# Two fp16 convolution layers: which engine prepares the two tile forms, and who evicts the last layer

## The diff under test

ACT normalises all 10 loaded rows of a strip on all partitions, in one fp16 and one fp32 pass, two strips ahead. From these rows both forms are made: DVE copies the first nine rows of both parts into `below`; the partitions from 96 up of `own` then take their rows one line down, the high part by ACT in l1 and by DVE in l3, the low part by POOL in both; DVE rewrites the first 32 partitions of `below`. PSUM is evicted in halves: by DVE with the residual in l1, by ACT with a constant bias in l3, after which DVE corrects the first and last column, and in the first and last strip of four also a row, in place.

```diff
-        exact = [sb(f"exact{k}", [P, GS + 1, W]) for k in range(2)]
-        up_hi = [sb(f"up_hi{k}", [P, (GS + 1) * PW], FP16) for k in range(LB)]
-        up_lo = [sb(f"up_lo{k}", [P, (GS + 1) * PW], FP16) for k in range(LB)]
-        down_hi = [sb(f"down_hi{k}", [P, GS * PW], FP16) for k in range(LB)]
-        down_lo = [sb(f"down_lo{k}", [P, GS * PW], FP16) for k in range(LB)]
+        exact = [sb(f"exact{k}", [P, GS + 2, W]) for k in range(2)]
+        own = [sb(f"own{k}", [P, 2, (GS + 2) * PW], FP16) for k in range(LB)]
+        below = [sb(f"below{k}", [P, 2, (GS + 1) * PW], FP16) for k in range(LB)]
+        own_hi, own_lo = [x[:, 0, :] for x in own], [x[:, 1, :] for x in own]
...
+            def normalise(n, u, at, k, b):
+                act.wait_ge(loaded[k], (at + (M0 + 1)) * 16)
+                act.wait_ge(tile_done[k % 2], u * 2 + (4 * M0 + 3))
+                act.wait_ge(lo_done, n + (N0 + 1))
+                act.sem_inc(act_passed, 1)
+                for out in (inside(own_hi[k]), exact[k % 2][:, :, :]):
+                    nc.scalar.activation(out, raw[k][:, :, :], ACT.Identity, bias=n_bias[:, bass.ds(b, 1)],
+                                         scale=n_scale[:, bass.ds(b, 1)]).then_inc(own_done, 1)
+
+            def row_above(n, k):
+
+                act.wait_ge(copied, n + (N0 + 1))
+                nc.scalar.activation(own_hi[k][3 * C:P, PW:PW + ROWS], below[k][3 * C:P, 0, 0:ROWS], ACT.Identity) \
+                    .then_inc(above_hi, 1)
+
+            def evict(u, k):
+                h = k % 2
+                act.wait_ge(stored[h], (u + 2 * M0) * 16 + 1)
+                for j in range(2):
+                    act.wait_ge(tile_done[h], u * 2 + (4 * M0 + 6 + j))
+                    nc.scalar.activation(res[h][:, j * 1024:(j + 1) * 1024],
+                                         ps[:, h, 2 * j:2 * j + 2, :].rearrange("p j n -> p (j n)"), ACT.Identity,
+                                         bias=size[:, 6:7], scale=size[:, 4:5]).then_inc(taken[h], 1)
+
+            def body(m, last):
+                per = STRIPS // LB
+                b = [B - 1] * 2 if last else [act.snap(m // per), act.snap((m + 1) // per)]
+                for k in range(LB):
+                    if not (last and k >= LB - 2):
+                        n, u, at, k2 = ahead(m, k, 2)
+                        normalise(n, u, at, k2, b[(k + 2) // LB])
+                    if not fused and not (last and k == LB - 1):
+                        n, u, at, k1 = ahead(m, k, 1)
+                        row_above(n, k1)
+                    if fused:
+                        evict(m * 2 + k // 2, k)
+
...
-                    for out in (inside(up_hi[k][:, :]), exact[k % 2][:, :, :]):
-                        for first, last, off in ((0, 3 * C, 1), (3 * C, P, 0)):
-                            ins = nc.scalar.activation(out[first:last, :, :], raw[k][first:last, off:off + GS + 1, :],
-                                                       ACT.Identity, bias=n_bias[first:last, bass.ds(b, 1)],
-                                                       scale=n_scale[first:last, bass.ds(b, 1)])
-                        ins.then_inc(up_done, 1)
...
+            def low(n, k, first=False):
+                pool.wait_ge(own_done, n * 2 + (N0 * 2 + 2))
+                if not first:
+                    pool.wait_ge(above_lo, n + N0)
+                pool.sem_inc(pool_passed, 1)
+                nc.gpsimd.tensor_tensor(inside(own_lo[k]), exact[k % 2][:, :, :], inside(own_hi[k]), ALU.subtract) \
+                    .then_inc(lo_done, 1)
+
+            def row_above(n, k):
+                pool.wait_ge(copied, n + (N0 + 1))
+                pool.sem_inc(pool_passed, 1)
+                nc.gpsimd.tensor_copy(own_lo[k][3 * C:P, PW:PW + ROWS], below[k][3 * C:P, 1, 0:ROWS]) \
+                    .then_inc(above_lo, 1)
+
...
+                    if not (last and k == LB - 1):
+                        n, u, at, k1 = ahead(m, k, 1)
+                        row_above(n, k1)
+                    if not (last and k >= LB - 2):
+                        n, u, at, k2 = ahead(m, k, 2)
+                        low(n, k2)
+
...
+                    pe.wait_ge(below_done, n + (N0 + 1))
+                    if not fused:
+                        pe.wait_ge(above_hi, n + 1)
+                    pe.wait_ge(above_lo, n + (N0 + 1))
+                    pe.wait_ge(taken[h], u * 2 + (M0 * 4 + 1))
...
+                flat_rows = first_last[:, :, :].rearrange("p g w -> p (g w)")
+                link(nc.vector.memset(flat_rows, 0.0))
+                link(nc.vector.tensor_tensor(first_last[:, 0, :], inner[:, 0, :], inner[:, 1, :], ALU.subtract))
+                link(nc.vector.tensor_tensor(first_last[:, 2, :], inner[:, 3, :], inner[:, 1, :], ALU.subtract))
+                link(nc.vector.tensor_copy(size[:, 6:7], inner[:, 1, 1:2]))
+                link(nc.vector.tensor_scalar(edges[:, :], inner[:, 1, 0:W:W - 1], size[:, 6:7], None, ALU.subtract))
...
-            def below(n, k):
-
-                dve.wait_ge(up_done, n * 2 + (N0 * 2 + 1))
-                nc.vector.tensor_copy(down_hi[k][:, :], up_hi[k][:, 0:GS * PW]).then_inc(whole_done, 1)
+            def shift(n, k):
+
+                dve.wait_ge(own_done, n * 2 + (N0 * 2 + 1))
+                nc.vector.tensor_copy(below[k][:, 0, :], own_hi[k][:, 0:(GS + 1) * PW])
                 dve.wait_ge(lo_done, n + (N0 + 3))
-                nc.vector.tensor_copy(down_lo[k][:, :], up_lo[k][:, 0:GS * PW]).then_inc(whole_done, 1)
-                dve.wait_ge(whole_done, n * 2 + (N0 * 2 + 2))
-                for part in (slice(0, C), slice(3 * C, P)):
-                    nc.vector.tensor_copy(down_hi[k][part, :], up_hi[k][part, PW:(GS + 1) * PW])
-                    ins = nc.vector.tensor_copy(down_lo[k][part, :], up_lo[k][part, PW:(GS + 1) * PW])
-                ins.then_inc(pad_ready, 1)
+                nc.vector.tensor_copy(below[k][:, 1, :], own_lo[k][:, 0:(GS + 1) * PW]).then_inc(copied, 1)
+                dve.wait_ge(copied, n + (N0 + 1))
+                if fused:
+                    nc.vector.tensor_copy(own_hi[k][3 * C:P, PW:PW + ROWS], below[k][3 * C:P, 0, 0:ROWS])
+                for part, tile in ((0, own_hi), (1, own_lo)):
+                    ins = nc.vector.tensor_copy(below[k][0:C, part, PW:PW + ROWS], tile[k][0:C, 2 * PW:2 * PW + ROWS])
+                ins.then_inc(below_done, 1)
 
             def finish(n, u, k, m):
 
                 h = k % 2
-                dve.wait_ge(stored[h], (u + 2 * M0) * 16 + 1)
-                odd = m % (STRIPS // LB)
-                for j in range(NT):
-                    dve.wait_ge(tile_done[h], (u + 2 * M0) * NT + (j + 2))
-                    if j == NT - 1:
-                        dve.sem_inc(strip_done, 1)
-                    o = res[h][:, j * 512:(j + 1) * 512]
-                    if fused:
-                        at = odd if (k == 0 and j == 0) else odd + 1 if (k == LB - 1 and j == NT - 1) else 1
-                        add = inner[:, bass.ds(at, 2), :].rearrange("p g w -> p (g w)")
-                    else:
-                        add = raw[k][:, 1 + 2 * j:3 + 2 * j, :].rearrange("p g w -> p (g w)")
-                    nc.vector.scalar_tensor_tensor(o, ps[:, h, j, :], size[:, 4:5], add, ALU.mult, ALU.add) \
-                        .then_inc(res_ready[h], 1)
-                dve.wait_ge(res_ready[h], (u + (2 * M0 + 1)) * NT + 1)
+                if fused:
+                    dve.wait_ge(taken[h], u * 2 + (4 * M0 + 3))
+                    rows = res[h][:, :].rearrange("p (g w) -> p g w", w=W)
+                    ends = rows[:, :, 0:W:W - 1]
+                    ins = nc.vector.tensor_tensor(ends, ends, edges[:, :].unsqueeze(1).to_broadcast([P, GS, 2]), ALU.add)
+                    if k in (0, LB - 1):
+                        ins.then_inc(patched, 1)
+                        dve.wait_ge(patched, m * 2 + (1 if k == 0 else 2))
+                        row = res[h][:, 0:W] if k == 0 else res[h][:, (GS - 1) * W:GS * W]
+                        which = m % (STRIPS // LB) + (0 if k == 0 else 1)
+                        ins = nc.vector.tensor_tensor(
+                            row, row, first_last[:, bass.ds(which, 1), :].rearrange("p g w -> p (g w)"), ALU.add)
+                    ins.then_inc(fixed, 1)
+                    dve.wait_ge(fixed, n + 1)
+                else:
+                    dve.wait_ge(stored[h], (u + 2 * M0) * 16 + 1)
+                    for j in range(2):
+                        dve.wait_ge(tile_done[h], u * 2 + (4 * M0 + 6 + j))
+                        nc.vector.scalar_tensor_tensor(
+                            res[h][:, j * 1024:(j + 1) * 1024], ps[:, h, 2 * j:2 * j + 2, :].rearrange("p j n -> p (j n)"),
+                            size[:, 4:5], raw[k][:, 1 + 4 * j:5 + 4 * j, :].rearrange("p g w -> p (g w)"),
+                            ALU.mult, ALU.add).then_inc(taken[h], 1)
```

(84 more changed lines are left out.)

## The program it belongs to

```python
x = x + _L0_conv_ref(_gn(x), ...)          # tile-normalised 3x3 convolution
x = x + _L1_conv_ref(_gn(x), W, b)         # 3x3 convolution, padding 1, plus bias
x = x + _L2_conv_ref(_gn(x), alpha, w)     # fractional Fourier transform, 1x1 mix
x = x + _L3_conv_ref(_gn(x), ...)          # 1x1 then depthwise 3x3, batch norm, gelu, offsets, grid sample

def _L1_conv_ref(x, W, b):
    out = jax.lax.conv_general_dilated(x, W, window_strides=(1, 1), padding=((1, 1), (1, 1)), ...)
    return out + b[None, :, None, None]
# in _L3_conv_ref
out = jnp.einsum('oi,bihw->bohw', proj_w[:, :, 0, 0], x) + proj_b[None, :, None, None]
h = jax.lax.conv_general_dilated(out, dw_w, window_strides=(1, 1), padding=((1, 1), (1, 1)), feature_group_count=C, ...)
h = h + dw_b[None, :, None, None]
```

## Where the time went without the edit

| what | us |
| --- | --- |
| time, median of 3 runs (11189.98 to 11193.38) | 11190.86 |
| the profiled execution's own time | 11190.47 |
| its span | 11188.7 |
| busy in the span: PE / DVE / ACT / POOL | 9179.1 / 9622.6 / 7692.4 / 4664.2 |
| l1: first and last start of DVE's quarter evictions (512 of them) | 1832.0, 3072.5 |
| l3: first and last start of DVE's quarter evictions (512 of them) | 7933.1, 9175.4 |
| 300 us of l1 (2400 to 2700), busy PE / DVE / ACT / POOL | 251.48 / 288.43 / 282.88 / 136.79 |
| 300 us of l3 (8100 to 8400), busy PE / DVE / ACT / POOL | 251.33 / 288.86 / 284.03 / 136.87 |

### Its profile

How to read it: one execution, slowest core, us unless ns; L and a number is a source line. 1 busy time by engine, 2 the same in 40 slices (tenths; PEclk the granted TensorE clock), 3 DMA queues, 4 the chain that set the end, 5 groups by cost and what they waited for, 6 DMA issues and landing times. The chain is left out here.

```text
span 11188.7 us, 143250 instructions
## 1 busy us (share of the span) xinstructions
PE 9179.1 (82%) x47173; PEld 3890.6 (35%) x47174; DVE 9622.6 (86%) x10911; ACT 7692.4 (69%) x5134; POOL 4664.2 (42%) x1412
## 2 busy tenths in 40 slices
PE   0499996888869999999999999996688876666665
PEld 0133333444424444444444444442344432222222
DVE  8777777999957888888888888886799989999999
ACT  0477776999847777777777777773799975555454
POOL 0377774444412222222222222220344447777777
PEclk9999998999989999999999999997899998888888
DMA  9566665666624666666666666666566668777776
GB/s 376 218 230 229 230 229 189 242 244 240 231 61 114 209 208 209 208 210 208 209 209 209 209 209 209 208 209 234 220 242 240 243 228 283 274 270 277 274 271 228
DMA packets 776602, 2528.63 MB, mean 226 GB/s; under 512 B 62065, under 2 KB 464881, under 8 KB 596209
## 3 DMA queue, kind: packets, MB, share of 16 engines
q1 hardware_dynamic: 776560, 2528.15, 65.9%
HBM read 1579.99 MB, written 947.91 MB: 226 GB/s over the span
## 5 line engine op out<-in xcount | busy, mean ns | idle before, releaser
L1301 PE MATMUL ft_psb<-ft_col_m,ft_zh 128*128 128x512 f16 x8192 | 2436.9, 379 | 0.0
L748 POOL TENSOR_TENSOR l_up_lo<-l_exact,l_up_hi 128x2304 f16<-128x2304 f32 x256 | 1129.9, 4414 | 1738.1 <-ACT l_exact L736 1738.1
L1047 PE MATMUL sp_ps<-sp_h,sp_woff 128*128 128x512 f32 x2048 | 1203.9, 742 | 772.1 <-DVE sp_res L1100 766.3
L1359 POOL CAST ft_xh<-ft_raw 128x2048 f16<-128x2048 f32 x128 | 242.1, 1891 | 3540.3 <-DVE ft_raw L1456 3540.3
L775 PE MATMUL l_ps<-l_up_hi,l_w_hi 128*64 128x512 f16 x3072 | 1193.8, 389 | 444.0 <-DVE l_down_lo L846 442.5
L1301 PE MATMUL ft_psb<-ft_col_m,ft_zl 128*128 128x512 f16 x4096 | 1552.4, 379 | 0.0
L522 PE MATMUL l_ps<-l_pad,l_wt 128*64 128x512 f32 x6144 | 1320.2, 593 | 37.8 <-POOL l_pad L423 37.8
L736 ACT ACTIVATE l_up_hi<-l_raw,l_n_bias,l_n_scale 96x2304 f16<-96x2304 f32 (+1 forms) x512 | 1183.5, 2311 | 193.5 <-DMA l_raw<-x_dram 117.1
L1290 PE MATMUL ft_psa<-ft_row_m,ft_xh 128*128 128x512 f16 x4096 | 1224.6, 381 | 81.0 <-POOL ft_xl L1361 42.7
L1450 DVE SCALAR_TENSOR_TENSOR ft_zl<-ft_psa,ft_zh 128x1024 f16<-128x1024 f32 x512 | 624.4, 1219 | 691.7 <-ACT ft_zh L1371 691.7
L775 PE MATMUL l_ps<-l_down_hi,l_w_hi 128*64 128x512 f16 x3072 | 1194.5, 389 | 0.0
(11 more groups left out here) (259 smaller groups left out, 20609.3 us busy)
## 6 DMA issues: line engine op xcount, KB each, us to landing
l_raw<-x_dram SPq DMA_DIRECT2D x256, 1280.0 KB, 7.3
x_dram<-l_res SPq DMA_DIRECT2D x256, 1024.0 KB, 4.7
ft_pair<-both_dram SPq DMA_DIRECT2D x256, 1024.0 KB, 7.9
l_raw<-in_xr SPq DMA_DIRECT2D x128, 1280.0 KB, 7.2
xs_raw<-in_xr SPq DMA_DIRECT2D x128, 1024.0 KB, 4.8
ft_raw<-x_dram SPq DMA_DIRECT2D x512, 256.0 KB, 8.4
both_dram<-ft_mg SPq DMA_DIRECT2D x512, 256.0 KB, 7.1
both_dram<-ft_an SPq DMA_DIRECT2D x512, 256.0 KB, 3.4
```

Of the source, the lines that this page charges most:

```text
L748: nc.gpsimd.tensor_tensor(inside(up_lo[k][:, :]), exact[k % 2][:, :, :], inside(up_hi[k][:, :]), ALU.subtract).then_inc(lo_done, 1)
L1047: ins = nc.tensor.matmul(ps[:, half, a, j, :], woff[:, a, :], hb[k][:, at:at + 512], start=True, stop=True)
L1301: ins = nc.tensor.matmul(ps_b[:, i % 2, pc, :], z[i][:, wc, im * W + pc * P:im * W + (pc + 1) * P], col_m[:, half, wc, 1 - im:3 - im, :].r ...
L1359: nc.gpsimd.tensor_copy(xh[k][:, :, :, :], raw[k][:, :, :, :]).then_inc(xh_ready, 1)
```

## Measured

The edit cost 3.6% of the run time.

The changed kernel takes 11593.99 us (median of 4 runs, 11589.8 to 11595.38) against 11191.12 us before: a ratio of 1.036, 95% interval 1.0347 to 1.0373. The profiled execution's span is 11593.5 us.

A forecast was written before the change was run, and what follows sets the result against it. The prediction took turns between DVE's fast copies and POOL's operations to bound both convolutions. To 11191.12 us before it added +63 us in l1 and +290 us in l3, and stated 11,520 us, range 11,200 to 11,800.

The forecast's parts named there:

- DVE's fast copies and POOL's operations exclude each other: Both convolutions: POOL's time and DVE's fast copies add up, and the change lengthens POOL's share; slower was given 0.77.
- The second layer's strip: l1: subtraction 4.9, POOL's copy 1.9, nine-row copies 1.57, small copies 1.38, rest 0.45; 10.2 us against 9.71, +63 us.
- one loop: l1: POOL's copy waits for DVE's, the subtraction follows it, and DVE's next copy follows that; together 10.2 us a strip.
- DVE's eviction and statistics hidden behind the subtraction: l1: DVE's eviction and statistics (2.5 us for four) hide behind POOL, so they are not in the 10.2 us.
- hand-offs and the copy of the statistics: l1: the last term of the strip's sum, hand-offs and the statistics copy, 0.45 us of 10.2 us.
- The last layer's strip: l3: 12 us a strip taken on average, +290 us in all.
- strips at 10.9: l3: one more small copy than in l1 makes a strip 10.9 us.
- strips at 13.7 us: l3: strips whose two-SBUF-input corrections wait out a whole subtraction, with the statistics (2.5 us) only after it; 13.7 us.
- The other side: Both convolutions: copies mostly slip past POOL, strips take 8.2 to 8.5 us, about 10,820 us; faster was given 0.2.

## Afterwards

### Why the prediction was right, and where its terms were off

The main cause of the measured +403 us (11191 to 11594 us): in the last convolution layer POOL's subtraction of 4.9 us gets its turn between two of DVE's three small copies (each moves one part's rows on 32 partitions). DVE works in order, so its corrections and 2.5 us of statistics start only when the subtraction is over. The two small copies that rewrite the first 32 partitions of `below` take 7.59 us a strip instead of 1.29, and the strip grew from 9.76 to 12.96 us. The second layer's convolution kept its pace, 9.75 and 9.71 us.

- The forecast was slower, 11,520 us, on the ground that DVE's fast copies and POOL's operations exclude each other. That held. With the first of the three small copies (the high part's row copy into `own`) moved from DVE to ACT in the last layer, the kernel took 11516 us, with DVE's corrections left out 11527 us, with both 11109 us: 485 us saved where the two savings alone add up to 144. Own times of the pieces can't give that; an order that both edits are needed to break does. ACT's eviction, the other suspect, was still there in the run with both.
- The Trainium skill, page "SBUF — State Buffer", section "Who interferes with whom", says that DVE's copies in their two-port modes contend with GpSimd for a shared pair of ports, an exclusive lock that is held for a whole instruction, and that a DVE operation with two SBUF inputs contends with a GpSimd operation that reads SBUF. The traces agree that copies and two-input operations wait: the last of the three small copies in the last layer, 0.69 us by itself, ended 0.54 us after POOL's subtraction, and a column correction of 16 elements, 0.17 us by itself, lasted 3.53 us and ended 0.05 us after it in the run with the row copy on ACT.
- The second layer's strip was put at 10.2 us, +63 us in all; it took 9.71 us, -5 us. It was summed as one loop of POOL's subtraction and row copy and DVE's copies, with DVE's eviction and statistics hidden behind the subtraction. That form held, though only just: the statistics end 0.13 us after the subtraction, so DVE's own queue is as full as the loop. The terms were too long: recorded times of neighbouring instructions overlap, so two nine-row copies took 1.44 us and not 1.57, and two small copies with POOL's row copy between them 3.00 and not 3.28; with the subtraction's 4.9 us this leaves 0.37 us for hand-offs and the copy of the statistics, put at 0.45.
- So the gain in the second layer went into a wait. Two of four small copies were removed (1.38 us), and the other two went from 1.29 to 3.00 us, because POOL's row copy runs between them. With POOL's row copy left out, and POOL held back until both small copies were done, the strip took 8.35 us. With it left out but POOL not held back it took 12.51 us.
- The last layer's strip was put at 12 us, as a mean of strips at 10.9 and strips at 13.7 us; it took 12.96 us. The step that was mis-sized is this mean (its 13.7 us also holds 0.3 us that it doesn't account for: 10.9 and 2.5 us of statistics make 13.4). It was worked out with three small copies that run one after the other, and then the corrections that wait out the subtraction, in some strips. The trace shows the copies themselves split by POOL's turns, in every strip. The corrections, 0.17 and 0.43 us in the changed kernel, did not wait for the subtraction. They do so only where the copies don't: the column correction took 3.53 us with the row copy on ACT, and 4.29 us in a strip with POOL held back.
- The other side, 10,820 us with 8.2 to 8.5 us a strip, needed copies that slip past POOL. One such layer was made: 8.35 us with POOL's row copy left out and its start moved. The changed kernel has no such strip.
- That the total came out near is in part luck. The second layer was put 68 us too long (+63 against -5) and the last 116 us too short (+290 against +406), and the two errors offset. By the forecast's own terms the sum was 11,544 us, 24 more than the 11,520 stated.

Left open: a kernel with all the work and the right order in every strip. Holding POOL back in the last layer until the three copies were done, all work kept, gave 11482 us, 112 us less than the changed kernel where 250 were expected: PE then waited for POOL's row copy, and the eviction came late, in half of the strips looked at. No run that keeps all the work was faster than the kernel before.

### What to carry to other kernels

Where two engines exclude each other, sum their time and write down the turns: a queue of short operations on one engine, with the other engine already released, lets a long operation in after the first of them. Release the other engine when the whole set is done, not at its first usable part; in the second layer, with POOL's row copy left out, that one wait was worth 540 us with the same work. It is worth less where a third engine waits for the operation that is held back: 112 us in the last layer, where PE waits for POOL's row copy. And put work that needed no turn here, such as statistics or an eviction from PSUM, behind the last operation that does.

### What the runs showed of the hardware

- An engine does not keep its turn over operations that follow each other with no wait between. In the last layer POOL's row copy, issued 0.14 us after the start of DVE's first small copy, came in ahead of the second, and the subtraction ahead of the third (7.59 us for these two). Taking POOL's row copy of 1.9 us out of the second layer's strip cost 363 us, since the longer subtraction took its turn.
- The exclusion doesn't ask for common partitions: in the second layer DVE's small copies work on partitions 0 to 31, POOL's row copy on 96 to 127, and still they run in turns (3.00 us for two copies of 0.69).
- Blocked time is recorded as the operation's duration. DVE is shown 97% busy in the last layer, but its small copies average 3844 ns there and 684 ns where POOL is held back: 2 x 3.16 = 6.3 of 12.96 us a strip are waiting. The first sign here was one shape with two durations, not idle time.
- TensorE's granted clock was 0.98 in the second layer and 0.89 in the last layer of the changed kernel, where PE was busy 212 of 300 us, so part of the time it ran at 1.2 and not 2.4 GHz; it was 1.00 with the strip of 8.35 us, where PE was busy 286 of 300 us.
